# A decoder layer: batch 1 is normalized and projected while batch 0's projections are still being rotated, and a bank of the maxima holds batch 0's rotated sums

## The chip, the cores and the metric

The kernel runs on one core of one Trainium2 chip. The metric is device microseconds of one execution; of several runs the median counts, and lower is better.

## What is computed

A decoder layer in float32 on 8 batches of 512 tokens with 256 channels, each part on the normalized state and added to it:

```python
x = x + self_attention(layernorm(x))          # causal, 16 heads of 16, rotary on half of each head
x = x + cross_attention(layernorm(x), ctx)    # 16 heads, masked keys
x = x + mixture(layernorm(x))                 # 8 experts; each takes its 512 highest-scored tokens
```

In the self attention, queries and keys of a batch are a projection of the normalized state (256 to 2 x 128 rows each), and the rows that carry positions are turned: `q*cos + swapped(q)*sin`.

## The kernel before

**Turns and groups.** The function `attention` works in 16 turns: turn t below 8 is the self attention of batch t, then come the cross attentions. A turn has 4 groups of 4 heads, a group 16 score tiles. The function `program` writes one list of steps for all engines, each put at a due time; each engine runs down the list and does what is its own in it. The order of every engine, and of SP's DMA queue, is therefore fixed ahead of time, and semaphores do the rest. What is due before the first scores is a prologue that takes place once.

**Steps of a turn.** `ln` (statistics, VectorE, line 901), `norm` (reciprocal deviation in six small linked operations, GpSimd, line 488 and `deviation`, line 466), `scale` (the normalization itself, GpSimd, line 491 and `normalize`, line 475), `xt` (two transposes on TensorE; ScalarE writes a rounded high part, line 835, VectorE the rest, line 954), then four `qk` projections: query and key, each in two halves of 128 rows, six matmuls each (line 597 in `three`). Of these, batch 0's second query half and second key half are turned by VectorE alone (lines 958 to 972: product with the cosine, shuffle, product with the sine, sum, cast to the high part, difference). All others are begun by VectorE (lines 979 and 980) and finished by GpSimd (`rotate`, lines 521 and 522; `split_qk`, lines 482 and 483). `stack` then copies high and low parts by three DMAs for each projection into `qst` and `kst`, which hold the operands of the scores (SP, line 389): twelve DMAs of 256 KB for a turn. Which parts may be written when is kept by `q_pool`, `q_vector` and `stacked`.

**The maxima.** Before a group's scores come its `p1` steps: 16 products of queries and keys (TensorE, line 667) into three banks `ps_p1` in turn, of which VectorE takes row maxima (line 940). TensorE turns them (`mt`, line 732), VectorE negates them (line 1005), and SP copies them into a row of `qst` (`shift`, line 399). With that row the score products `st` (line 647) come out shifted, and ScalarE takes the exponential (line 823). The maxima of a group are due 29 score tiles before it, so batch 1's projections, due in the same stretch, stand between them in the list.

**The prologue.** Weights are folded and turned in the banks `ps_p1`, `ps_st` and `ps_o`; ScalarE writes the constants of both buffers of `qst` and `kst` (`clear`, line 791; the second buffer at line 868). VectorE and ScalarE run pieces of the list between the preparations: `first`, `second`, `third` and `fourth` on VectorE, `first` and `scores` on ScalarE. On VectorE the statistics of batch 1 are taken out of the list and put ahead (line 1065). The values `v` of batches 0 and 1 are copied from the bank by VectorE (line 994), those of the cross attentions by ScalarE (line 851).

**Banks.** Projections, transposes and other short results alternate between the two banks of `ps_m`. The n-th waits until the (n-2)-th has been read, by VectorE (`m_free`) or by ScalarE (`h_done`), as `evicted` says.

Of the kernel before, what the change touches and what calls it, by code (L numbers as in the profile page):

```python
# [4 lines left out]
F32 = mybir.dt.float32  # L5
# [39 lines left out]
def is_cross(t):  # L45
    return t >= B
# [17 lines left out]
def by_scalar(s):  # L64

    return s[0] == "xt3" or (s[0] in ("qk", "v") and is_cross(s[1]) and (s[0] == "v" or s[2] == 0))
# [7 lines left out]
def program():  # L74
# [3 lines left out]
    def put(u, *step):  # L78
        at.setdefault(u, []).append(step)
# [17 lines left out]
    for t in range(TURNS):  # L97
# [3 lines left out]
        put(far - 4 if t == 1 else far + 10, "ln", t)  # L101
        put(far - 4 if t == 1 else far + 13, "norm", t)
# [3 lines left out]
        for i in range(4):  # L106
            at_qk = far + ((19, 36, 43, 50) if t == 1 else (35, 43, 51, 59))[i]
            put(at_qk, "qk", t, i // 2, i % 2)
            put(at_qk + 2, "rotate", t, i // 2, i % 2)
            put(at_qk + 4, "split_qk", t, i // 2, i % 2)  # L110
            put(far + (65, 66, 75, 76)[i], "stack", t, i // 2, i % 2)
        put(near + 11, "v", t, 0)
# [55 lines left out]
def attention(nc, x_in, x1, x_out, table, dram, ident, identb, logits):  # L168
    ctx = ExitStack()
    with ctx:  # L170
# [3 lines left out]
        def sem(n):  # L174
            return ctx.enter_context(nc.semaphore(n))
# [110 lines left out]
        q_vector = sem("q_vector")  # L286
        stacked = sem("stacked")
# [161 lines left out]
        def _(pool):  # L449
# [35 lines left out]
            def run(steps):  # L485
                for s in steps:
# [4 lines left out]
                    elif kind == "scale":  # L491
# [298 lines left out]
        def _(act):  # L790
# [26 lines left out]
            def step(s):  # L817
# [7 lines left out]
                elif kind == "pv" and s[2:] == (TT - 1, GH - 1):  # L825
# [4 lines left out]
                    nc.scalar.activation(oraw[:, :], ps_o[:, :], ACT.Copy).then_inc(o_raw, 1)  # L830
                elif high_first(s):
# [14 lines left out]
                    elif kind == "v":  # L846
                        t = s[1]
                        act.wait_ge(pv_done, GROUPS * (t - 1))
# [18 lines left out]
            nc.scalar.activation(wo[:, 0, :, :], wc_raw.rearrange("p (a c) -> p a c", a=KT), ACT.Copy).then_inc(prep_hi, 1)  # L867
            clear(1)
            for s in STEPS[first:scores]:
                step(s)  # L870
# [11 lines left out]
        def _(dve):  # L882
# [15 lines left out]
            def run(steps):  # L898
                for s in steps:
# [26 lines left out]
                    elif kind == "p1":  # L926
# [12 lines left out]
                        else:  # L939
                            nc.vector.tensor_tensor_reduce(out=bank, in0=bank, in1=tri[:, S - keys:S], scale=1.0, scalar=-3.0e38,  # L940
                                                           op0=ALU.add, op1=ALU.max,
                                                           accum_out=mx[:, g % 2, at:at + 1]).then_inc(max_done, 1)
                    if kind == "rest":
                        s = s[1:]
                        kind = s[0]
                    elif kind not in M_KINDS or high_first(s):
                        continue
# [8 lines left out]
                    elif kind == "qk":  # L956
                        t, side, r = s[1:]
                        if turned_by_vector(s):
                            a, b = xres[:, 0:2, :], xres[:, 2:4, :]
                            a, b = (v.rearrange("p a c -> p (a c)") for v in (a, b))  # L960
                            if side == 0:
                                dve.wait_ge(rope_loaded, 16)
                            nc.vector.tensor_tensor(out=a, in0=bank, in1=cosb, op=ALU.mult)
                            ins = nc.vector.stream_shuffle(b, bank, [i ^ 8 for i in range(32)])
                            ins.then_inc(m_free, 1)
                            dve.wait_ge(m_free, FREED[s] + 1)
                            link(nc.vector.tensor_tensor(out=b, in0=b, in1=sinb, op=ALU.mult))
                            link(nc.vector.tensor_tensor(out=a, in0=a, in1=b, op=ALU.add))
                            link(nc.vector.tensor_copy(qk_h[:, side, r, :], a))
                            nc.vector.tensor_tensor(out=qk_l[:, side, r, :], in0=a, in1=qk_h[:, side, r, :].bitcast(F32),  # L970
                                                    op=ALU.subtract).then_inc(q_vector, 1)
                            dve.wait_ge(q_vector, side + 1)
# [12 lines left out]
                    elif kind == "v":  # L985
                        t = s[1]
                        if t == 0:
                            dve.wait_ge(pool_prep, 3)
# [40 lines left out]
            statistics = [("ln", 1)]  # L1029

# [34 lines left out]
            run(statistics)  # L1065
            run(STEPS[second:third])
            dve.wait_ge(small_loaded, 80)
            run([s for s in STEPS[third:fourth] if s not in statistics])
# [696 lines left out]
```

## Time and profile before

| | us |
|---|---|
| median of 3 runs (1238.74 to 1241.83) | 1239.3 |
| profiled execution | 1239.75 |
| its span, first to last instruction | 1238.0 |
| TensorE busy | 1134.5 (92%) |
| VectorE busy | 967.8 (78%) |
| ScalarE busy | 720.3 (58%) |
| GpSimd busy | 584.9 (47%) |
| mean granted clock of TensorE | 0.955 of full speed |

The rows come from one profiled execution. A row of the timeline has its start and length in us, engine, line, operation, tile written and tiles read, count, and in brackets the engine's idle time before it with what ended that. `ps_p` is `ps_p1`; PE is TensorE, DVE VectorE, ACT ScalarE, POOL GpSimd, and SPq the DMA issues of SP. A line in a row is one of the kernel before.

### The profile page before, as it was taken

What the parts mean: (1) busy time and instruction counts of PE and PEld (TensorE: products, weight loads), DVE (VectorE), ACT (ScalarE), POOL (GpSimd) and SP (SyncE); (2) the same over time, 40 slices, a digit from 0 to 9 for tenths busy, and PEclk for the clock granted to TensorE, in tenths of its full rate; (3) what the DMA queues carried; (4) which work ended last, traced back from release to release, by engine and by line L of the source; (5) the groups of instructions that cost most, each with busy time, mean ns of one, the idle gap of its engine ahead of it and who ended that gap; (6) DMA issues with size and microseconds to landing.
All of it is one profiled execution on the core that took longest, in us unless ns stands there. A gap on an engine that the chain in (4) does not pass through costs nothing. (4 is left out here: it accounts for less than half of the span.)

```text
span 1238.0 us, 21965 instructions
## 1 busy us (share of the span) xinstructions
PE 1134.5 (92%) x7659; PEld 673.0 (54%) x7662; DVE 967.8 (78%) x2620; ACT 720.3 (58%) x1459; POOL 584.9 (47%) x676
## 2 busy tenths in 40 slices
PE   5599999999999999999999999999998539999997
PEld 2354546555555554545445445454343317988896
DVE  6678888888888788888888888888881577666653
ACT  6026555555555656677777777767666124566553
POOL 4666675866759553426363535350303104354524
PEclk9669999999999999999999999999999658999999
DMA  5541534515345253343534252414101515444413
GB/s 176 120 90 49 121 80 106 108 53 120 86 114 119 96 138 88 88 112 83 123 92 105 86 109 81 103 52 104 52 14 40 197 13 164 129 112 112 112 27 35
DMA packets 89328, 117.91 MB, mean 95 GB/s; under 512 B 12065, under 2 KB 59105, under 8 KB 89090
## 3 DMA queue, kind: packets, MB, share of 16 engines
q1 hardware_dynamic: 83074, 107.97, 33.8%
q0 software_dynamic: 6144, 8.52, 4.1%
q8 instruction: 63, 1.03, 0.4%
q14 instruction: 47, 0.39, 0.1%
HBM read 48.63 MB, written 16.91 MB: 53 GB/s over the span
## 5 line engine op out<-in xcount | busy, mean ns | idle before, releaser
L823 ACT ACTIVATE probs<-ps_st 128x512 f32<-128x512 f32 (+3 forms) x1024 | 476.6, 519 | 252.6 <-PE ps_st L647 248.3
L667 PE MATMUL ps_p<-kst,qst 63*128 63x512 f32 (+3 forms) x1024 | 372.1, 429 | 14.5 <-DVE mx L940 13.0
L647 PE MATMUL ps_st<-qst,kst 64*128 64x512 f32 (+3 forms) x1024 | 362.8, 420 | 9.5 <-ACT probs L823 8.5
L938 DVE TENSOR_REDUCE mx<-ps_p 128x1 f32<-128x512 f32 x512 | 325.3, 681 | 58.7 <-PE ps_p L667 57.8
L647 PEld LDWEIGHTS ps_st<-qst,kst 64*128 64x128 f32 x1024 | 166.2, 186 | 264.1 <-ACT probs L823 216.4
L940 DVE CUSTOM_DVE_ANT_0 ps_p<-ps_p,tri 128x128 f32<-128x128 f32 (+3 forms) x512 | 239.2, 512 | 16.5 <-PE ps_p L667 14.4
L628 PE MATMUL ps_o<-probs,vals 128*32 128x512 f32 (+3 forms) x2048 | 232.6, 527 | 0.0
L667 PEld LDWEIGHTS ps_p<-kst,qst 63*128 63x128 f32 x1024 | 169.4, 187 | 29.5 <-DVE mx L940 21.4
L468 POOL TENSOR_SCALAR lnw<-mv 128x4 f32<-128x4 f32 x24 | 5.0, 210 | 283.1 <-DVE mv L917 282.9
L533 POOL TENSOR_SCALAR_AFFINE_SELECT probs<-probs 128x512 f32<-128x512 f32 x128 | 79.5, 635 | 103.4 <-ACT probs L823 103.4
L1267 POOL DMA_INDIRECT out_dram<-moe_part,moe_ids x32 | 58.7, 1834 | 75.5 <-DVE moe_part L1686 69.1
L1358 PE MATMUL moe_ps_h<-moe_tok_h,moe_w 128*128 128x512 f32 x256 | 92.0, 407 | 1.3 <-DVE moe_tok_l L1626 0.6
L1461 ACT ACTIVATE moe_relu<-moe_ps_h,moe_b 128x512 f32<-128x512 f32 x64 | 44.1, 689 | 67.9 <-PE moe_ps_h L1358 66.9
L1371 PE MATMUL moe_ps_y<-moe_w,moe_hid_h 128*128 128x256 f32 x448 | 82.9, 284 | 0.0
L477 POOL TENSOR_SCALAR xn<-xin,mv,lnw 128x256 f32<-128x256 f32 x64 | 79.0, 1244 | 1.7
L597 PE MATMUL ps_m<-xt_h,wqk 128*128 128x512 f32 x192 | 75.8, 438 | 3.5 <-DVE xt_l L954 3.0
L628 PEld LDWEIGHTS ps_o<-probs,vals 128*32 128x32 f32 x2048 | 40.5, 108 | 69.6 <-issue 63.0
L1258 POOL DMA_INDIRECT moe_tok<-rows_with_scores,moe_ids x32 | 37.1, 1159 | 83.8 <-DVE moe_ids L1609 76.5
L1661 DVE TENSOR_TENSOR moe_hid_l<-moe_relu,moe_hid_h 128x512 fp32r<-128x512 f32 x60 | 41.5, 692 | 42.4 <-ACT moe_hid_h L1464 42.3
L1371 PEld LDWEIGHTS moe_ps_y<-moe_w,moe_hid_h 128*128 128x128 f32 x448 | 72.4, 191 | 3.5
L940 DVE DVE_READ_ACCUMULATOR2_ANT mx<- 128x1 f32 x512 | 70.7, 138 | 0.0
L1371 PE MATMUL moe_ps_y<-moe_w,moe_hid_l 128*128 128x256 f32 x224 | 63.3, 283 | 0.0
(259 smaller groups left out, 1945.9 us busy)
## 6 DMA issues: line engine op xcount, KB each, us to landing
qst<-qk_h SPq DMA_DIRECT2D x64, 256.0 KB, 4.7
kst<-qk_h SPq DMA_DIRECT2D x64, 256.0 KB, 5.0
qst<-qk_l SPq DMA_DIRECT2D x32, 256.0 KB, 5.4
kst<-qk_l SPq DMA_DIRECT2D x32, 256.0 KB, 5.2
moe_w1r<-in_w_dram SPq DMA_DIRECT2D x8, 1024.0 KB, 5.1
moe_w2r<-in_w_dram SPq DMA_DIRECT2D x8, 1024.0 KB, 9.3
xin<-in_x_dram SPq DMA_DIRECT2D x8, 512.0 KB, 3.8
xres<-in_x_dram SPq DMA_DIRECT2D x8, 512.0 KB, 4.0
```

What stands on the lines that cost most here:

```text
L477: last = nc.gpsimd.tensor_scalar(out=xn[:, t, :], in0=x[:, t, :], scalar1=mv[:, i, t, 0:1], scalar2=lnw[:, i, 1, t:t + 1], op0=ALU.subtrac ...
L533: nc.gpsimd.affine_select(out=own, in_=own, compare_op=ALU.is_ge, fill=0.0, base=0, pattern=[[0, GH], [1, P]], channel_multiplier=-1).then ...
L597: last = nc.tensor.matmul(out, c if x_first else a, a if x_first else c, start=(n == 0), stop=(n == 3 * KT - 1))
L628: last = nc.tensor.matmul(ps_o[32 * j:32 * j + 32, lo:S], vals[:, t % 2, kt, at:at + 32], probs[:, kt, j, 0:S - lo], start=(kt == 0), stop ...
L647: last = nc.tensor.matmul(out, kst[rows, t % 2, pair, kt * P:(kt + 1) * P], qst[rows, t % 2, pair, lo:S], start=True, stop=not masked)
L667: last = nc.tensor.matmul(ps_p1[:, i % 3, 0:keys], qst[rows, t % 2, pair, qt * P:(qt + 1) * P], kst[rows, t % 2, pair, 0:keys], start=True ...
L823: nc.scalar.activation(probs[:, kt, j, 0:n], ps_st[:, i % 2, 0:n], ACT.Exp, scale=float(DH) ** -0.5).then_inc(exp_done, 1)
L938: nc.vector.tensor_reduce(mx[:, g % 2, at:at + 1], bank, AX.X, ALU.max).then_inc(max_done, 1)
L940: nc.vector.tensor_tensor_reduce(out=bank, in0=bank, in1=tri[:, S - keys:S], scale=1.0, scalar=-3.0e38, op0=ALU.add, op1=ALU.max, accum_ou ...
L1267: nc.gpsimd.indirect_dma_start(out=out[:, :], out_offset=bass.IndirectOffsetOnAxis(ap=ids[:, e, c:c + 1], axis=0), in_=part[:, e % 2, c, : ...
L1358: last = nc.tensor.matmul(ps_h[:, i % 2, :], w1[:, q, wp, k, ft * P:(ft + 1) * P], xp[:, q, k, :], start=(n == 0), stop=(n == 3 * KT - 1))
L1371: last = nc.tensor.matmul(ps_y[:, c, 0:C], hid(xp, e, ft)[:, at], w2[:, q, wp, ft, :], start=(ft == 0 and n == 0), stop=(ft == FT - 1 and ...
```

## The change

Statistics, deviation and scale of batch 1 move ahead in the list: `ln` and `norm` now stand around batch 0's first projection, and `scale`, still after its fourth, is done by VectorE instead of GpSimd. Batch 1's second projection is due right after the first, ahead of all products for the maxima. In batch 0's two rotations on VectorE the product with the cosine and the sum go to a bank of `ps_p1` instead of an SBUF tensor, ScalarE makes the high part, and the difference becomes a step of its own, `turn_low`, one projection later. Batch 0's values are copied by ScalarE. ScalarE writes the second buffer's constants after batch 1's transposes instead of before batch 0's projections. No other function is touched; the search of the experts' thresholds is as it was.

```diff
 def by_scalar(s):
-    return s[0] == "xt3" or (s[0] in ("qk", "v") and is_cross(s[1]) and (s[0] == "v" or s[2] == 0))
+    return s[0] == "xt3" or (s[0] == "v" and (is_cross(s[1]) or s[1] == 0)) or (s[0] == "qk" and is_cross(s[1]) and s[2] == 0)
...
-        put(far - 4 if t == 1 else far + 10, "ln", t)
-        put(far - 4 if t == 1 else far + 13, "norm", t)
+        put(far - 30 if t == 1 else far + 10, "ln", t)
+        put(far - 28 if t == 1 else far + 13, "norm", t)
         put(far - 4 if t == 1 else far + 15, "scale", t)
...
-            at_qk = far + ((19, 36, 43, 50) if t == 1 else (35, 43, 51, 59))[i]
+            at_qk = far + ((19, 20, 43, 50) if t == 1 else (35, 43, 51, 59))[i]
...
+        if t == 0:
+            put(far + 52, "turn_low", 0)
+            put(far + 61, "turn_low", 1)
...
-                    elif kind == "scale":
+                    elif kind == "scale" and s[1] != 1:
...
+                elif turned_by_vector(s):
+                    side, r = s[2:]
+                    act.wait_ge(q_sum, side + 1)
+                    nc.scalar.activation(qk_h[:, side, r, :], ps_p1[:, side, :], ACT.Copy).then_inc(q_high, 1)
...
-                        act.wait_ge(pv_done, GROUPS * (t - 1))
+                        if t == 0:
+                            act.wait_ge(pool_prep, 3)
+                        else:
+                            act.wait_ge(pv_done, GROUPS * (t - 1))
...
+            second = STEPS.index(("xt", 1, 1)) + 1
+            for s in STEPS[first:second]:
+                step(s)
             clear(1)
-            for s in STEPS[first:scores]:
+            for s in STEPS[second:scores]:
                 step(s)
...
+                    elif kind == "turn_low":
+                        side = s[1]
+                        dve.wait_ge(q_high, side + 1)
+                        nc.vector.tensor_tensor(out=qk_l[:, side, 1, :], in0=ps_p1[:, side, :], in1=qk_h[:, side, 1, :].bitcast(F32),
+                                                op=ALU.subtract).then_inc(q_vector, 1)
+                    elif kind == "scale" and s[1] == 1:
+                        dve.wait_ge(pool_chain, 12)
+                        dve.wait_ge(m_ready, M[("xt", 0, 1)] + 1)
+                        for tt in range(TT):
+                            last = nc.vector.tensor_scalar(out=xn[:, tt, :], in0=xin[:, tt, :], scalar1=mv[:, 0, tt, 0:1],
+                                                           scalar2=lnw[:, 0, 1, tt:tt + 1], op0=ALU.subtract, op1=ALU.mult)
+                        last.then_inc(xn_ready, 1)
...
-                            a, b = xres[:, 0:2, :], xres[:, 2:4, :]
-                            a, b = (v.rearrange("p a c -> p (a c)") for v in (a, b))
+                            a, b = ps_p1[:, side, :], xres[:, 2 * side:2 * side + 2, :].rearrange("p a c -> p (a c)")
                             if side == 0:
                                 dve.wait_ge(rope_loaded, 16)
+                                dve.wait_ge(prep_raw, 3)
                             nc.vector.tensor_tensor(out=a, in0=bank, in1=cosb, op=ALU.mult)
...
-                            link(nc.vector.tensor_tensor(out=a, in0=a, in1=b, op=ALU.add))
-                            link(nc.vector.tensor_copy(qk_h[:, side, r, :], a))
-                            nc.vector.tensor_tensor(out=qk_l[:, side, r, :], in0=a, in1=qk_h[:, side, r, :].bitcast(F32),
-                                                    op=ALU.subtract).then_inc(q_vector, 1)
-                            dve.wait_ge(q_vector, side + 1)
+                            nc.vector.tensor_tensor(out=a, in0=a, in1=b, op=ALU.add).then_inc(q_sum, 1)
...
-            statistics = [("ln", 1)]
...
-            run(statistics)
             run(STEPS[second:third])
             dve.wait_ge(small_loaded, 80)
-            run([s for s in STEPS[third:fourth] if s not in statistics])
+            run(STEPS[third:fourth])
```

## Rows read from the trace of the kernel before

**Rows 1.** The page: busy time of each engine over the span.
```profile
PE 1134.5 (92%) x7659; PEld 673.0 (54%) x7662; DVE 967.8 (78%) x2620; ACT 720.3 (58%) x1459; POOL 584.9 (47%) x676
```

**Rows 2.** Busy time of two stretches; columns as in the first line.
```profile
core 0: us, PE busy (x) PEld busy (x) DVE busy (x) ACT busy (x) POOL busy (x), PEclk, DMA share, GB/s
...
78.00:90.00 12.00, 11.97 (x47) 7.31 (x50) 10.50 (x44) 6.32 (x14) 3.34 (x6) 0.50 0.83 177
90.00:930.00 840.00, 821.83 (x5670) 429.13 (x5662) 723.73 (x2010) 542.90 (x1179) 424.52 (x520) 1.00 0.38 92
```

**Rows 3.** Timeline: ScalarE's first exponentials.
```profile
78.98 1.26 ACT L823 ACTIVATE probs<-ps_st 128x512 f32<-128x512 f32 x2 [22.82 <-PE ps_st L647]
```

**Rows 4.** Timeline: SP's issues of batch 0's stack, first, seventh and last.
```profile
34.18 1.24 SPq L389 DMA_DIRECT2D qst<-qk_h  x2
...
41.65 0.53 SPq L389 DMA_DIRECT2D kst<-qk_h  x1
...
44.80 0.66 SPq L389 DMA_DIRECT2D kst<-qk_h  x1
```

**Rows 5.** Busy time of the stretches of the stack (columns as in rows 2).
```profile
42.00:44.00 2.00, 0.00 (x0) 0.00 (x0) 1.58 (x5) 0.00 (x0) 1.67 (x5) 0.97 0.85 208
44.00:50.00 6.00, 0.43 (x2) 0.46 (x3) 0.00 (x0) 0.00 (x0) 5.23 (x6) 0.63 1.07 209
50.00:52.00 2.00, 1.51 (x8) 1.10 (x6) 0.61 (x1) 1.05 (x2) 0.00 (x0) 0.50 0.05 8
```

**Rows 6.** Timeline: batch 1's scale, transposes and first projection, then the first maxima.
```profile
44.59 4.84 POOL L477 TENSOR_SCALAR xn<-xin,mv,lnw 128x256 f32<-128x256 f32 x4
...
49.57 1.94 PE L690 MATMUL ps_m<-ident,xn 128*128 128x128 f32 x8 [7.95 <-POOL xn L477]
...
53.08 0.77 PE L597 MATMUL ps_m<-xt_h,wqk 128*128 128x512 f32 x1 [1.57 <-DVE xt_l L954]
...
55.91 0.47 PE L667 MATMUL ps_p<-kst,qst 63*128 63x128 f32 x2
```

**Rows 7.** Timeline: the first reduction, batch 1's second and third projections.
```profile
57.26 0.29 DVE L940 CUSTOM_DVE_ANT_0 ps_p<-ps_p,tri 128x128 f32<-128x128 f32 x1
...
59.28 0.69 DVE L979 TENSOR_TENSOR ocomp<-ps_m,late 128x512 f32<-128x512 f32 x1 [1.42 <-PE ps_m L597]
...
62.79 0.80 PE L597 MATMUL ps_m<-xt_h,wqk 128*128 128x512 f32 x1
...
65.76 0.69 DVE L979 TENSOR_TENSOR rope<-ps_m,late 128x512 f32<-128x512 f32 x1 [1.80 <-PE ps_m L597]
```

**Rows 8.** Timeline, VectorE: batch 1's last statistics; sum and difference of batch 0's rotation.
```profile
26.91 0.38 DVE L917 BATCH_NORM_AGGREGATE mv<-stats 128x2 f32<-128x6 f32 x4
...
30.58 1.67 DVE L968 TENSOR_TENSOR xres<-xres 128x512 f32<-128x512 f32 x1
...
33.05 1.66 DVE L970 TENSOR_TENSOR qk_l<-xres,qk_h 128x512 fp32r<-128x512 f32 x1
```

**Rows 9.** Timeline, GpSimd: end of its first rotation; a later one, up to the next.
```profile
32.81 1.34 POOL L483 TENSOR_TENSOR qk_l<-rope,qk_h 128x512 fp32r<-128x512 f32 x1
...
57.45 1.27 POOL L521 TENSOR_TENSOR rope<-rope,late 128x512 f32<-128x512 f32 x1 [8.03 <-DVE rope L980]
...
62.12 1.26 POOL L521 TENSOR_TENSOR ocomp<-ocomp,late 128x512 f32<-128x512 f32 x1
```

**Rows 10.** One line: VectorE's normalization of the last turn; ns minimum, median, maximum.
```profile
L923 DVE TENSOR_SCALAR xn<-xres,mv,lnw x4: 408/410/412, 967.4 to 968.3; 128x256 f32<-128x256 f32 x4
```

**Rows 11.** Timeline, GpSimd: the six operations of a later deviation, first and last.
```profile
88.37 0.20 POOL L468 TENSOR_SCALAR lnw<-mv 128x4 f32<-128x4 f32 x1 [1.22 <-DVE mv L917]
...
90.61 0.20 POOL L473 TENSOR_TENSOR lnw<-lnw 128x4 f32<-128x4 f32 x1
```

**Rows 12.** Timeline, TensorE: the maxima of groups 0, 2 and 4 are turned.
```profile
74.33 0.38 PE L732 MATMUL ps_m<-ident,mx 128*16 128x128 f32 x1
...
97.36 0.28 PE L732 MATMUL ps_m<-ident,mx 128*16 128x128 f32 x1
...
121.90 0.28 PE L732 MATMUL ps_m<-ident,mx 128*16 128x128 f32 x1
```

More of the change, by code:

```diff
@@ L286, in attention @@
         q_vector = sem("q_vector")
+        q_sum = sem("q_sum")
+        q_high = sem("q_high")
         stacked = sem("stacked")
@@ L958, in run @@
                         if turned_by_vector(s):
-                            a, b = xres[:, 0:2, :], xres[:, 2:4, :]
-                            a, b = (v.rearrange("p a c -> p (a c)") for v in (a, b))
+                            a, b = ps_p1[:, side, :], xres[:, 2 * side:2 * side + 2, :].rearrange("p a c -> p (a c)")
                             if side == 0:
                                 dve.wait_ge(rope_loaded, 16)
+                                dve.wait_ge(prep_raw, 3)
                             nc.vector.tensor_tensor(out=a, in0=bank, in1=cosb, op=ALU.mult)
-                            ins = nc.vector.stream_shuffle(b, bank, [i ^ 8 for i in range(32)])
-                            ins.then_inc(m_free, 1)
+                            nc.vector.stream_shuffle(b, bank, [i ^ 8 for i in range(32)]).then_inc(m_free, 1)
                             dve.wait_ge(m_free, FREED[s] + 1)
                             link(nc.vector.tensor_tensor(out=b, in0=b, in1=sinb, op=ALU.mult))
-                            link(nc.vector.tensor_tensor(out=a, in0=a, in1=b, op=ALU.add))
-                            link(nc.vector.tensor_copy(qk_h[:, side, r, :], a))
-                            nc.vector.tensor_tensor(out=qk_l[:, side, r, :], in0=a, in1=qk_h[:, side, r, :].bitcast(F32),
-                                                    op=ALU.subtract).then_inc(q_vector, 1)
-                            dve.wait_ge(q_vector, side + 1)
+                            nc.vector.tensor_tensor(out=a, in0=a, in1=b, op=ALU.add).then_inc(q_sum, 1)
                         elif not is_cross(t):
@@ L986, in run @@
                         t = s[1]
-                        if t == 0:
-                            dve.wait_ge(pool_prep, 3)
                         if t >= 2:
```

## The prediction

> **What bounds the kernel now.** I read the page first and then the table of stretches, to see which stage can give time back at all. TensorE is busy 92% of the span [rows 1], but that is an average: from 90 to 930 us it is busy 821.83 of 840 us at full clock [rows 2], and whatever starts that stretch sooner ends the program sooner, if nothing in it holds a time of its own. All edits lie ahead of it, in the first 79 us, so the question is what sets the moment of the first exponential. ScalarE waits 22.82 us for it, until 78.98 [rows 3], and what it waits for is the chain of batch 0's maxima.
>
> The timeline shows that chain in three pieces. First the stack: twelve DMAs of 256 KB, issued by SP from 34.18 (when GpSimd ends its first rotation) to 45.46 [rows 4]. The DMA engines are at a share of 1.07 until 50.0 us with one dip to 0.85, and 0.05 of the next 2 us makes 0.1 us more [rows 5]; so the stack ends at 50.1 and is a transfer limit, counted from its first issue. Second, TensorE's order: the first product for the maxima (line 667) stands behind the transposes of batch 1 and behind its first projection. GpSimd normalizes batch 1 only after its second rotation, from 44.59 for 4.84 us; the transposes start at 49.57, the projection at 53.08, the first product at 55.91 [rows 6]. By then the stack has been there for over 5 us. Third, from 55.91 to the first exponential VectorE reduces the products, and each of batch 1's other three projections stands in TensorE's order ahead of more of them, so that VectorE runs dry behind each. For the third projection TensorE starts at 62.79 and VectorE, after 1.80 us of waiting, takes it up at 65.76 [rows 7].
>
> **The change, part by part.** The title speaks of maxima and of a search of thresholds; no line of the search is in the diff, and I cost that at nothing.
>
> VectorE's two rotations of batch 0. Sum, cast and difference go from 30.58 to 34.71, 4.13 us, the sum alone 1.67 and the difference 1.66 [rows 8]. The sum now lies in a PSUM bank, the cast is ScalarE's, and the difference is taken one step later. An operation of VectorE on 128x512 with a PSUM input takes 0.69 [rows 7], so 1.38 is left of 4.13: 2.75 us saved for each rotation, 5.5 for both (ends: nothing, if PSUM does not help, and this). It lies beside the stack's transfer, and only lets the parts behind it be in time. Why the SBUF forms are slow is in the same rows: the difference that starts at 33.05 ends at 34.71, and GpSimd's subtraction, which began before it at 32.81, ends at 34.15 [rows 8, 9].
>
> The scale of batch 1 goes from GpSimd (4.84 us) to VectorE. The nearest row is the same instruction at the end of the attention, 410 ns for one [rows 10], so 1.6 us for four. It could be slower here because GpSimd rotates meanwhile; the upper bound is that each of the four sits out one GpSimd operation of 1.27 us [rows 9], 5.1 us more; a gain is excluded, since the work is new to VectorE. I take 1.6, and let the upper end be a rival. In that row's stage GpSimd is idle, so this choice is the least certain of the list.
>
> The Trainium skill, page "SBUF — State Buffer", section "Who interferes with whom", speaks against this part: VectorE and GpSimd share a port pair that one of them holds for a whole instruction, and a tensor_scalar between SBUF tensors can need it, while the same page frees an instruction with one SBUF input from it. By that rule the PSUM sum gains what I said and the scale may pay the upper bound; the difference ending 0.56 us after GpSimd's subtraction agrees with the rule. Without the rule the scale costs 1.6 us.
>
> GpSimd computes the deviation of batch 1 before its first rotation instead of after the second. Six small operations take 2.44 us from 88.37 to 90.81 where nothing disturbs them [rows 11]. They begin when the statistics are there, 26.91 + 0.38 = 27.29 [rows 8], and end at 29.8. Queued behind them are the first rotation, the first stack and with it all twelve DMAs. So the rotation begins at 29.9, later than now; but VectorE's sums no longer contend with it, and the clean one lasts 57.45 to 62.16, or 4.71 us [rows 9]. It ends at 34.6, against 34.15: the stack starts 0.45 us later. This is the one cost on the path.
>
> The stack. SP's order is as before, so the first issue is at 34.6. The later pieces are ready in time: VectorE's first at about 33.2; GpSimd's second at 34.6 + 4.7 = 39.3, or 40.6 if the scale's four operations delay it, against 41.65 [rows 4]; VectorE's second at about 38, or 43 by the upper bound. The first six DMAs keep the engines busy to 43.3, nine to 47. So the dip of 0.4 us goes, and the end stays at 50.1 + 0.45 - 0.4, with the semaphore some 0.4 later: **50.6 us**, ends 50.0 and 52.0 (DMAs a tenth slower). The next input and the key mask are issued earlier, but behind the twelve on the same queue.
>
> ScalarE takes two casts and the four copies of batch 0's values, and writes the constants of buffer 1 after all that. The operation in [rows 3] is 0.63 us for 128x512, so casts and copies are under 2.6 us, and four times 128x2048 are under 10.1; begun at about 40, that ends before 51. It waits first for each sum, then for the values; queued behind are batch 1's casts and the constants. The cover is the 22.82 us of idle; if it were gone, the exponentials would wait for the rest of the ten. Cost: nothing.
>
> Batch 1's projections. VectorE frees the bank of the third projection of batch 0 at about 32.6 and that of the fourth at 34.4; TensorE makes the values by 38, ScalarE empties them by 38.3, and the normalized batch is there at 37.5. Transposes to first projection took 3.5 us (49.57 to 53.08) [rows 6], so the first begins at 41 and, with at most 2.97 us for each as in [rows 7], the two are done at 47. TensorE then idles until the stack has landed, and VectorE has read both banks by 48.5. So the first product moves from 55.91 to 50.6: **5.3 us**.
>
> Inside the maxima stage, the first two projections' rotations (a product of 0.69 and a shuffle that I take as long, 1.38 each) and the wait for the second, 1.42 [rows 7], are gone. From first product to VectorE's third projection it was 9.85 us. Now: 0.5 to the first reduction (an estimate: a product of 0.47 for two [rows 6]); then what ran from the first reduction at 57.26 to TensorE's turn to the third projection at 62.79, 5.53 us, less 1.38 and 1.42, so 2.73; and 2.97 for the projection (62.79 to 65.76): 6.2 us. From there the order is the old one. **3.7 us** more. The first exponential comes 9.0 us sooner, at 70.0. GpSimd's splits of batch 1 wait for the stack as before, end at 54.4 and are wanted at 56.8.
>
> Does the rest follow? Maxima of group 0 are turned at 74.33, of group 2 at 97.36, of group 4 at 121.90 [rows 12]: 11.5 us a group in the stretch that has half clock [rows 2], 12.3 in the next. So the low clock costs that stretch nothing visible, and where it ends in the new one changes little; I allow 1.5 us both ways.
>
> Sum: 1239.75 (profiled execution; span 1238.0 and 1.75 around it) - 5.3 - 3.7 = 1230.75. The median of the runs is 0.45 under that execution, so **1230.3 us**.
>
> **The rivals.** (A) The scale pays the port: normalized at 42.6, projections done at 52. The first reduction comes at 53.5, not 51.1. 2.4 us of 9.0 are lost, **1232.7**. For it: the 1.66 us rows. Against: VectorE's four are issued back to back, and GpSimd has only some of its operations left.
>
> (B) Only the start moves: TensorE, at half clock after its idle, still keeps VectorE dry as long as before in the maxima stage. 5.3 us gained, **1234.5**. Against: one projection and two rotations have left the stage.
>
> (C) The change does not do what it says for the end: the first exponential comes sooner, but a wait for batch 1's stack or values takes it back within two groups, **1239**. Against: those follow the same order at the same distance.
>
> (D) Slower: ScalarE's constants, now written from about 40 on, share SBUF with the stack's DMAs and stretch these. They price the gain away once the stack ends after 59.6 rather than 50.6, so if the DMAs lose over a third of their rate for the whole of 16 us; with half the rate, 1.0 share to 0.5, the end would be near 65.6 and the time **1245**. Against: the constants overlap only half of the transfer. By the same section of the page "SBUF — State Buffer" of the Trainium skill DMAs and engines never contend, which would strike this rival out; the two stretches of [rows 5] that hold the transfer have no ScalarE work in them, so they can't show it.
>
> **How the numbers follow.** Chances: forecast 0.62, A 0.15, B 0.12, C 0.06, D 0.05. The low end is 1230.3 less 1.5 (the third projection at full clock) and 1.5 (the steady stretch): 1227. The high end takes in A and B: 1235.5. About 0.3%, or 3.7 us, is what a measurement can tell from none; faster is forecast, A and B, 0.89, same is C, slower is D.
>
> **What would show it.** Right: the first product near 50.6, right behind the last stack DMA; SP's first stack issue near 34.6; VectorE's sum at 0.7 us; two projections done before the first product; the first exponential near 70. A step is wrong if SP's first issue is later than 35.5, if the four scales take over 3 us, or if the DMA share in 36 to 50 us falls below 1. The prediction is wrong if the first exponential comes 9 us sooner and the end does not.

## The result and the profile after

The changed kernel takes **1234.33 us** (median of 14 runs, 1232.67 to 1236.68), the kernel before 1238.74 (14 runs beside them): a ratio of 0.997 [0.996, 0.998]. It is faster, by 4.4 us of the medians where 9 were forecast; that is 0.4% of the time, clear of the interval but small. The profiled execution took 1233.17 us, its span 1231.4.

The first piece is the front. The rows are from the timeline of the kernel after, GpSimd, VectorE, SP and TensorE (L475 is the deviation, L528 the rotation, L998 the sum, L970 the scale, L396 the stack, L352 the next input, L674 the products for the maxima):

```profile
25.17 0.38 DVE L934 BATCH_NORM_AGGREGATE mv<-stats 128x2 f32<-128x6 f32 x4
25.75 0.19 POOL L475 TENSOR_SCALAR lnw<-mv 128x4 f32<-128x4 f32 x1 [6.28 <-DVE mv L934]
28.27 1.63 POOL L528 TENSOR_TENSOR rope<-rope,late 128x512 f32<-128x512 f32 x1
28.78 0.70 DVE L998 TENSOR_TENSOR ps_p<-ps_p,xres 128x512 f32<-128x512 f32 x1
33.37 1.24 SPq L396 DMA_DIRECT2D qst<-qk_h  x2
34.54 4.04 DVE L970 TENSOR_SCALAR xn<-xin,mv,lnw 128x256 f32<-128x256 f32 x4
38.72 1.94 PE L697 MATMUL ps_m<-ident,xn 128*128 128x128 f32 x8 [4.43 <-DVE xn L970]
41.20 3.70 ACT L801 ACTIVATE kst<-zero 128x2048 fp32r<-128x2048 f32 x2
41.64 0.61 SPq L396 DMA_DIRECT2D kst<-qk_h  x1
43.68 0.41 SPq L352 DMA_DIRECT2D xin<-in_x_dram  x1
47.06 0.40 PE L604 MATMUL ps_m<-xt_h,wqk 128*128 128x512 f32 x1
51.40 0.77 PE L674 MATMUL ps_p<-kst,qst 63*128 63x128 f32 x3 [3.94 <-DMA kst<-qk_h]
```

Against [rows 4, 6, 8]: the sum is down from 1.67 to 0.70 us, both projections of batch 1 are done by 47.5, TensorE then stands 3.94 us, and its first product comes straight behind the last stack DMA, at 51.40 instead of 55.91. The moment at which batch 1's statistics end differs by over 2 us between executions of one kernel, so all that follows is counted from there (27.29 before, 25.55 after). So counted, SP's first stack issue moved from 6.89 to 7.82, the first product from 28.62 to 25.85. (VectorE computes these statistics right behind the same operation in both kernels, so they are a fair point to count from.)

The second piece is the maxima stage (timeline: VectorE's first reduction, its third projection, ScalarE's first exponential):

```profile
51.87 0.30 DVE L957 CUSTOM_DVE_ANT_0 ps_p<-ps_p,tri 128x128 f32<-128x128 f32 x1 [3.03 <-PE ps_p L674]
57.84 0.69 DVE L1005 TENSOR_TENSOR rope<-ps_m,late 128x512 f32<-128x512 f32 x1 [1.88 <-PE ps_m L604]
71.21 1.26 ACT L830 ACTIVATE probs<-ps_st 128x512 f32<-128x512 f32 x2 [20.16 <-PE ps_st L654]
```

From the first product to the third projection it is now 6.44 us, against 9.85 by [rows 6, 7]; to the first exponential 19.81, against 23.07. The exponential comes 45.66 us after the statistics instead of 51.69, so 6.0 us sooner.

The third piece is the rest. From the first exponential to the end of the span the kernel before took 1159.02 us and the changed one 1160.19, though no function in it was touched. The table of stretches shows where, with the long one that answers to [rows 2], and the last output products of the cross attention (columns as there); first the kernel after:

```profile
90.00:930.00 840.00, 821.15 (x5645) 428.45 (x5645) 718.68 (x1991) 544.68 (x1182) 424.69 (x519) 1.00 0.37 91
...
473.50:477.50 4.00, 4.00 (x15) 2.24 (x18) 1.82 (x4) 1.33 (x4) 0.64 (x1) 0.57 0.01 2
951.50:955.00 3.50, 3.50 (x19) 3.50 (x18) 0.69 (x1) 0.00 (x0) 0.00 (x0) 0.51 0.00 0
```

and the kernel before:

```profile
874.50:878.50 4.00, 3.87 (x16) 1.04 (x16) 2.54 (x6) 0.96 (x3) 3.56 (x7) 0.57 0.00 0
959.50:963.00 3.50, 3.43 (x27) 2.96 (x27) 1.46 (x3) 0.00 (x0) 0.00 (x0) 1.00 0.00 0
```

The column to read is the granted clock, the third from the end. The mean of 90 to 930 us is 1.00 in both, and hides that each kernel has one short stretch at half of full speed (1.2 of 2.4 GHz) in it. The one at 951.5 in the kernel after has no counterpart: the same products, begun at 959.06 in the kernel before, run there at 1.00. From the last turned maxima to the last normalization it is 38.01 us after, 36.50 before: these 1.5 us are given back at the very end of the attention in this pair of profiles.

### The profile page after: what moved, and what is told of

The parts are those of the page before. It is cut to its first block and busy times, and to the rows that moved or that the text cites. A ratio compares the mean times of both kernels' runs of the same rounds, so it can differ in the third digit from the quotient of the medians.

```text
span 1231.4 us, 21964 instructions
## 1 busy us (share of the span) xinstructions
PE 1132.5 (92%) x7659; PEld 672.9 (55%) x7662; DVE 965.3 (78%) x2618; ACT 722.9 (59%) x1465; POOL 579.6 (47%) x672
## 5 line engine op out<-in xcount | busy, mean ns | idle before, releaser
L674 PE MATMUL ps_p<-kst,qst 63*128 63x512 f32 (+3 forms) x1024 | 372.3, 431 | 17.0 <-DVE mx L957 11.5
L674 PEld LDWEIGHTS ps_p<-kst,qst 63*128 63x128 f32 x1024 | 170.4, 188 | 30.6 <-DVE mx L957 19.0
L475 POOL TENSOR_SCALAR lnw<-mv 128x4 f32<-128x4 f32 x24 | 4.7, 197 | 289.3 <-DVE mv L934 289.2
L484 POOL TENSOR_SCALAR xn<-xin,mv,lnw 128x256 f32<-128x256 f32 x60 | 72.7, 1224 | 1.6
```

Source lines behind the costliest of these rows:

```text
L484: last = nc.gpsimd.tensor_scalar(out=xn[:, t, :], in0=x[:, t, :], scalar1=mv[:, i, t, 0:1], scalar2=lnw[:, i, 1, t:t + 1], op0=ALU.subtrac ...
L674: last = nc.tensor.matmul(ps_p1[:, i % 3, 0:keys], qst[rows, t % 2, pair, qt * P:(qt + 1) * P], kst[rows, t % 2, pair, 0:keys], start=True ...
```

## The experiments

**Does the rest hold still?** The changed kernel and the kernel before were profiled again. after_again:

> The changed kernel unaltered, for a second profile. Counted from the end of batch 1's statistics, its first profile has the first product of the maxima at 25.85 us and the first exponential at 45.66, against 28.62 and 51.69 before: 6.0 us sooner, while the runs end only 4.4 us sooner. Theory 1: what is lost after the first exponential (1.7 us between the last maxima and the end in the profiled pair) is chance of one execution; then the distances from the statistics repeat within 0.4 us and the distance from the last maxima to the end differs from the first profile's by a microsecond or more. Theory 2: the change costs that time; then both distances repeat.

before_second and before_third:

> The kernel before unaltered, for a second profile. Its first has the first exponential at 78.98 us and 36.5 us from the last maxima to the last normalization, against 38.0 in the changed kernel's profiles, where 13 of the 24 last output products ran at half clock. Theory 1: that is the phase of the clock in one execution, so this profile may show either length; and the first exponential, 5.5 to 6.5 us later than the changed kernel's 71.2 to 71.7 in most executions, comes at 77 to 78. Theory 2: the change costs those 1.5 us; then 36.5 repeats.

> As before_second, for a third profile: both theories as there.

after_again: 1235.69 us (12 runs), ratio 0.997 [0.9959, 0.9982]. Its first exponential lies 46.19 us after the statistics, 0.5 more than in the first profile, and from there to the end it took 1163.06. From the last maxima to the end the two profiles are 0.5 us apart, so neither theory's signs came whole. The kernel before took 1158.75 and 1160.34 from its first exponential on (before_second, before_third), and its length from the last maxima to the last normalization was 36.5 us in the one and 38.0 in the other: those 1.5 us occur without the change. So most of the gain at the first exponential repeats, and the length behind it is not one number. To see whether that is chance, four more profiles were taken:

> The kernel before once more, to see how long it takes from its first exponential to its end. Theory 1, the length after the first exponential depends only on how many stretches at half clock fall into it, in either kernel: anything from 1158.8 to 1163 us. Theory 2, the change itself makes it longer: below 1160.5 us here, as in the three profiles of this kernel so far.

> The changed kernel once more, from its first exponential to its end. Theory 1, only the stretches at half clock that fall into it: anything from 1158.8 to 1163 us, below 1160 in some execution. Theory 2, the change makes it longer: above 1160 us here, as in the two profiles of this kernel so far.

> The kernel before once more, the same question as in the run before_fourth. Theory 1: from 1158.8 to 1163 us after the first exponential, with one of these two repeats above 1160.5. Theory 2: below 1160.5 us in both repeats.

> The changed kernel once more, the same question as in the run after_third. Theory 1: from 1158.8 to 1163 us after the first exponential, with one of these two repeats below 1160. Theory 2: above 1160 us in both repeats.

before_fourth 1158.98, before_fifth 1158.70; after_third 1162.96, after_fourth 1162.49. Theory 2's numbers came, and theory 1's for the pairs (one above 1160.5, one below 1160) did not. But that says only that the changed kernel was longer, not why.

**The next input behind the stack.** In the kernel after, the input for turn 2 is issued at 43.68, before the stack has landed. The edit makes SP wait for it:

```diff
 def xload(t):
+    if t == 2:
+        sp.wait_ge(stacked, 16 * STACK_DMAS)
```

> The changed kernel, but SP issues batch 2's input only when batch 0's stack has landed. Theory 1: the input's 512 KB, issued at 43.68 in the midst of the stack, shares the DMA engines with it and holds back the first product; then the first product comes 23.9 to 24.4 us after the statistics instead of 25.85, and the time falls by 1.5 to 2 us against the changed kernel. Theory 2: the stack is slowed by ScalarE's constants; then the first product stays at 25.8 and the time does not change.

Measured 1232.89 us (7 runs), ratio 0.9953 [0.9937, 0.9969]. Stretches of the stack, kernel after (columns as in [rows 5]):

```profile
34.50:43.50 9.00, 3.20 (x11) 2.67 (x12) 7.25 (x10) 5.10 (x9) 3.68 (x4) 0.63 1.04 221
43.50:51.00 7.50, 3.96 (x10) 2.70 (x9) 2.70 (x6) 5.64 (x5) 4.16 (x4) 0.73 1.05 222
51.00:52.00 1.00, 0.60 (x3) 0.50 (x3) 0.13 (x1) 0.04 (x1) 0.91 (x2) 0.50 0.08 28
```

and this experiment, with its rows of the timeline for SP and TensorE:

```profile
34.50:43.50 9.00, 5.12 (x17) 4.00 (x18) 6.11 (x11) 5.86 (x6) 3.16 (x3) 0.66 1.06 220
43.50:49.20 5.70, 1.34 (x5) 0.70 (x3) 1.92 (x4) 2.53 (x2) 4.82 (x4) 0.80 1.04 202
49.20:50.20 1.00, 0.00 (x0) 0.00 (x0) 0.00 (x0) 0.00 (x0) 0.24 (x1) 0.50 0.04 6
```

```profile
33.23 1.24 SPq L398 DMA_DIRECT2D qst<-qk_h  x2
...
50.19 0.42 SPq L354 DMA_DIRECT2D xin<-in_x_dram  x1
```

```profile
50.26 0.76 PE L676 MATMUL ps_p<-kst,qst 63*128 63x128 f32 x3 [5.43 <-DMA kst<-qk_h]
```

The share falls to 0.04 at 49.2 instead of 51.0 (the share up to 51.0 holds the input's own bytes), and from the first issue to the first product it is 17.03 us instead of 18.03. But the first product came no sooner: 25.95 us after the statistics, where theory 1 had 23.9 to 24.4 and the four profiles of the changed kernel have 25.85 to 26.01. The first issue is later by as much, 8.92 instead of 7.82, as GpSimd began its deviation later and took 1.84 us instead of 1.30 for the last operation of its first rotation. So this profile does not show what the input costs, though the median of the runs fell, from 1235.69 in after_again beside it.

Nor is the shorter transfer the input's doing. delay_2, further below, issues the input as the changed kernel does, and its stack starts at the same 33.37 as in the kernel after; the first product comes 17.12 us later, at 50.49 instead of 51.40. Its rows for SP and TensorE:

```profile
33.37 1.24 SPq L396 DMA_DIRECT2D qst<-qk_h  x2
...
42.60 0.41 SPq L352 DMA_DIRECT2D xin<-in_x_dram  x1
```

```profile
50.49 3.55 PE L674 MATMUL ps_p<-kst,qst 63*128 63x128 f32 x9 [4.75 <-DMA kst<-qk_h]
```

sum_in_sbuf, further below too, has 17.08 with the input in its place. What goes with the longer transfer is something else: a packet of 8 KB for the instruction queue q14 that falls into it. DMA queues from 34.7 to 50.3 in the kernel after (packets, MB, share); in delay_2 the same window has no second line:

```profile
q1 hardware_dynamic: 2025, 3.44, 106.3%
q14 instruction: 1, 0.01, 0.2%
```

From first issue to first product it is 18.0 to 18.2 us in the nine profiles that have both the packet and the input in the transfer, 17.36 with the packet alone (between_and_late), 17.08 and 17.12 with the input alone, and 17.03 with neither. No run moves the packet on purpose, so that it costs this 1.0 us is not shown; that the input alone costs it is excluded. The rest of the excess over the forecast is in the last row of xload_late: the engines are done at 49.2, and TensorE starts at 50.26, 1.06 us later.

**ScalarE's constants back in their old place.**

```diff
-            for s in STEPS[first:second]:
-                step(s)
             clear(1)
-            for s in STEPS[second:scores]:
+            for s in STEPS[first:scores]:
                 step(s)
```

> The changed kernel, but ScalarE writes the second buffer's constants where it did before, ahead of batch 0's projections. Theory 1 (the next input slows the stack): the first product stays 25.4 to 26.0 us after the statistics, no change in time within 0.5 us. Theory 2 (the constants slow the stack): the first product comes 2 us sooner, and so does the end.

Measured 1235.19 us (10 runs), ratio 0.9967 [0.9953, 0.9981], the first product 25.90 us after the statistics (25.85 with the change). The first product does not move, and the time is within 0.5 us of after_again's 1235.69: rival D had no price. In the kernel after, ScalarE writes its 128x2048 constants from 41.20 to 48.5 and the DMA share stays at 1.05. By the Trainium skill, page "SBUF — State Buffer", section "Who interferes with whom", a DMA never contends with a compute engine; this trace, with 1.05 beside 1.07 without ScalarE's work [rows 5], agrees.

**Batch 1's second projection back among the maxima.**

```diff
-            at_qk = far + ((19, 20, 43, 50) if t == 1 ...
+            at_qk = far + ((19, 36, 43, 50) if t == 1 ...
```

> The changed kernel, but batch 1's second projection stands among the maxima's products as before. The first product stays at 25.8 us after the statistics. If the stage from there to the first exponential is shortened by the earlier projection as forecast, it takes 19.8 + 2.8 to 3.3 us (1.42 of wait and 1.38 of rotation return) and the time is 2.8 to 3.3 us longer than the changed kernel's, that is about 1 us less than the kernel before's. Rival: VectorE waits as long either way, the stage stays within 1 us of 19.8 and so does the time.

Measured 1238.75 us (12 runs), ratio 1.0003 [0.9992, 1.0014], 3.06 us more than after_again beside it. The first product stands near where it was (26.15 from the statistics), and from there to the first exponential it is 23.81 us, somewhat more than in the kernel before (23.07, and 22.82 to 22.88 in the four other profiles of it). The loss sits where the edit is: up to VectorE's third projection it is 9.92 us against 6.44 in the kernel after and 9.85 before, and from there to the first exponential 13.88, as in all three repeats of the changed kernel. So the early projection bears 3.5 us at the first exponential. It does not bear the whole change: the first product here is still 2.5 us sooner than before. That the runs nevertheless end like the kernel before's fits its profile: the first exponential is only some 1.5 us sooner than before, and what follows it took 1163.2 us, where the kernel before has 1158.7 to 1160.3.

**The rotated sum in SBUF.** Everything else as changed; the product, the cast and the difference use an SBUF tensor:

```diff
-a, b = ps_p1[:, side, :], xres[...]
+a, b = craw[:, side, :], xres[...]
```

> The changed kernel, but the rotated sums lie in an SBUF tensor instead of a bank of the maxima. If the bank only lets the parts behind it be in time, VectorE's sums take 1.3 to 1.7 us instead of 0.70, batch 1's transposes come 2 to 3 us later, the first product of the maxima stays within 0.7 us of 51.4 and the time within 0.7 us of the changed kernel's. Rival: the bank is what the gain rests on; then the first product comes 2 us or more later and so does the end.

Measured 1235.7 us (12 runs; before 1237.39), ratio 0.9979 [0.9966, 0.9993]. VectorE's two sums in the timeline:

```profile
27.41 0.69 DVE L998 TENSOR_TENSOR craw<-craw,xres 128x512 f32<-128x512 f32 x1
...
32.37 1.66 DVE L998 TENSOR_TENSOR craw<-craw,xres 128x512 f32<-128x512 f32 x1
```

The first starts while GpSimd is in the small operations of its deviation and takes 0.69 us; the second starts 0.48 us behind a subtraction of GpSimd and takes 1.66. In the kernel after the second sum, in the bank, stands behind a GpSimd operation too:

```profile
33.29 1.74 POOL L528 TENSOR_TENSOR ocomp<-ocomp,late 128x512 f32<-128x512 f32 x1
...
33.93 0.70 DVE L998 TENSOR_TENSOR ps_p<-ps_p,xres 128x512 f32<-128x512 f32 x1
```

So it takes both to make a sum slow, the neighbour and two SBUF operands; the bank saves VectorE 1.0 us for the second sum and nothing for the first. Batch 1's transposes come 1.5 us later than in the kernel after, SP's first issue too (9.33 from the statistics), and the first product 0.4 to 0.6 (26.41, against 25.85 to 26.01), behind the stack as before. At the end these runs show no price for the bank in the title: the ratio's interval overlaps the changed kernel's.

**GpSimd's deviation between its two rotations**, with the input late as above (VectorE's wait moves with it):

```diff
-        put(far - 28 if t == 1 else far + 13, "norm", t)
+        put(far - 25 if t == 1 else far + 13, "norm", t)
...
-                        dve.wait_ge(pool_chain, 12)
+                        dve.wait_ge(pool_chain, 15)
```

> The changed kernel with two edits: batch 1's deviation stands between GpSimd's two rotations instead of ahead of both, and SP issues batch 2's input when the stack has landed. If the stack's first issue and its transfer set the first product, the first issue moves from 33.2 to about 30.6 us, the first product from 51.3 to 47.5 to 48.5, and the time falls by 2.5 to 4 us against the changed kernel. Rival: GpSimd's second rotation or VectorE's scale comes late for it, and the first product stays above 50; then no more than the 1 to 2 us of the late input is gained.

Measured **1231.75 us** (6 runs), ratio 0.995 [0.9933, 0.9968], the lowest median of all, though its interval overlaps that of xload_late. Timeline, GpSimd and SP:

```profile
30.58 1.30 POOL L492 TENSOR_TENSOR qk_l<-rope,qk_h 128x512 fp32r<-128x512 f32 x1
31.97 0.19 POOL L477 TENSOR_SCALAR lnw<-mv 128x4 f32<-128x4 f32 x1
...
37.88 1.26 POOL L492 TENSOR_TENSOR qk_l<-ocomp,qk_h 128x512 fp32r<-128x512 f32 x1
```

```profile
31.91 1.23 SPq L398 DMA_DIRECT2D qst<-qk_h  x2
...
39.17 0.53 SPq L398 DMA_DIRECT2D kst<-qk_h  x1
```

SP's first issue is at 6.53 from the statistics, but the second rotation now ends at 39.14, and the seventh DMA waits for it: that is what is late next. The first product came at 49.27, 23.89 from the statistics, later than expected, since the first issue is 1.5 us later than the forecast's 30.6 (5.05 from the statistics). It is 2.0 us sooner than in the changed kernel, and as much sooner than in xload_late, which holds the input back too: so these 2.0 are the deviation's.

**Is the rest longer in itself?** Four kernels put one to four further reductions into group 0's maxima, to move the first exponential by 0.7 to 2.8 us with nothing else touched:

```diff
+                        if g == 0 and keys == S and pl == 0 and r == 0:
+                            for _ in range(1):
+                                link(nc.vector.tensor_reduce(mx[:, 0, at:at + 1], bank, AX.X, ALU.max))
```

> One more reduction of 512 columns in group 0's maxima, about 0.7 us, so the first exponential comes some 0.7 us later and nothing else is touched. Theory 3, what follows the first exponential is as long as the stretches at half clock make it, and these lie fixed against the program's start: the length after the first exponential changes by over 1 us in at least one of the four delays, falls below 1160.2 us in one, and that kernel is not slower than the changed one. Rival, the changed program itself is longer there: 1160.2 to 1163.1 us in all four, and each run slower than the changed kernel by its delay, 0.7 us here.

> Two more reductions, about 1.4 us, as in delay_1. Theory 3: the most likely of the four to fall below 1160.2 us after the first exponential, as it lies then against the start most like the kernel before. Rival: 1160.2 to 1163.1 us, and 1.4 us slower than the changed kernel.

> Three more reductions, about 2.1 us, as in delay_1. Theory 3: between the lengths of delay_2 and delay_4, or below 1160.2 us too. Rival: 1160.2 to 1163.1 us after the first exponential, and 2.1 us slower than the changed kernel.

> Four more reductions, about 2.8 us, as in delay_1. Theory 3: longer again than the shortest of the four by over 1 us. Rival: 1160.2 to 1163.1 us after the first exponential, and 2.8 us slower than the changed kernel.

Medians (10 runs each) 1234.99, 1234.7, 1232.68 and 1235.62; ratios 0.998 [0.9967, 0.9993], 0.9965 [0.9948, 0.9981], 0.9963 [0.9951, 0.9974], 0.9983 [0.9967, 0.9999]. The delay itself did not happen: the first exponential came 46.36, 46.37, 46.33 and 46.14 us after the statistics, 46.19 to 46.35 in the three repeats of the changed kernel. VectorE's timeline in delay_4 shows where the added work went:

```profile
52.63 2.86 DVE L956 TENSOR_REDUCE mx<-ps_p 128x1 f32<-128x512 f32 x4
...
57.04 0.69 DVE L1008 TENSOR_TENSOR rope<-ps_m,late 128x512 f32<-128x512 f32 x1
```

The 2.86 us of the four added reductions went into the wait for the third projection (1.88 us in the kernel after, none here) and into further gaps behind it. In delay_1 to delay_3, with TensorE at half clock from the first product to the first exponential as in the three repeats, this stage took 20.33, 20.33 and 20.45 us, and 20.33 in the repeats: up to three reductions more on VectorE cost at most 0.12, so there TensorE sets its length. (delay_4 had 7.0 us of its 20.22 at full clock and can't be set beside them.) As a test of where the program lies against the clock the four are inconclusive. For the rival they are not: the lengths after the first exponential are 1162.59, 1162.49, 1158.84 and 1158.29, and two of them are as short as in the kernel before. So the changed program, with a little more work even, need not be longer there. The stretches tell the difference; delay_1 has three short ones,

```profile
456.00:460.00 4.00, 4.00 (x15) 2.44 (x18) 1.01 (x2) 1.04 (x3) 0.34 (x2) 0.57 0.00 0
476.50:480.50 4.00, 4.00 (x15) 2.48 (x18) 1.66 (x4) 1.29 (x5) 0.63 (x1) 0.57 0.01 2
...
954.50:958.00 3.50, 3.50 (x17) 3.50 (x18) 0.64 (x1) 0.00 (x0) 0.00 (x0) 0.51 0.00 0
```

and delay_4 runs the same work at full clock, and has one elsewhere:

```profile
454.00:458.00 4.00, 4.00 (x26) 1.85 (x24) 2.68 (x6) 2.64 (x6) 1.93 (x3) 1.00 0.00 0
474.50:478.50 4.00, 4.00 (x33) 1.58 (x30) 3.85 (x8) 2.31 (x7) 0.63 (x1) 1.00 0.24 58
865.50:869.50 4.00, 4.00 (x18) 1.22 (x17) 2.75 (x6) 1.08 (x2) 3.56 (x7) 0.57 0.00 0
```

In 4 us at half clock TensorE gets through 15 matmuls in place of 26 to 33. The same reading for all 18 profiles, by the time at half clock between 100 us and 960 us (added up from the table of stretches, in steps of half a microsecond):

| time at half clock, 100 to 960 us | first exponential to end, us | profiles |
|---|---|---|
| about 3.5 | 1158.3 to 1159.0 | before (4 of its 5), delay_3, delay_4 |
| about 7 | 1160.2, 1160.3 | after, before_third |
| about 10 | 1161.5 to 1163.1 | after_again, after_fourth, xload_late, sum_in_sbuf, between_and_late, clear_early, delay_1, delay_2 |
| about 14 | 1163.0, 1163.2 | after_third, second_late |

In these profiles the length follows the clock and not the kernel. The runs agree: over the 81 runs of the kernel before that have their clock on record the mean granted clock is 0.9559 of full speed and the mean time 1238.06, over 28 of the changed one 0.9541 and 1234.82. A line through both sets with one slope and two offsets puts them 4.3 us apart at an equal clock, 1.1 us more than the 3.2 of the means. Why the changed kernel meets more of these stretches stays open: the four kernels that were to move it did not move its first exponential.

## Why the prediction was right in its direction and wrong in its size

**What held.** The first product stands right behind the last stack DMA, two projections are done before it, the sum takes 0.70 us, the deviation 2.4, and the DMA share did not fall. The stage behind the first product is shorter because a projection and two rotations left it: second_late gives 3.5 us of it back. GpSimd's deviation does delay the stack, as the one cost on the path: without it the first product is 2.0 us sooner (between_and_late).

**The first term, 5.3 us, was 2.8** (2.6 to 2.8 in the repeats). Two of its sizes failed. The stack's first issue is 0.93 later than before, not 0.45: the deviation took what was said, but GpSimd's first operation still paid 1.63 us beside VectorE's product of two SBUF tensors, where I put 1.27. And from the first issue to the first product the sum has 16.0 us, 34.6 to 50.6, where the changed kernel took 18.0 to 18.2 and none of its variants under 17.0. Of these 2.0 us, 0.6 stand in the kernel before already. I read the stack's end, 50.1, from the DMA share and allowed "some 0.4" for the semaphore; its last DMA, issued at 44.80, landed 6.3 us later, at 51.1 (4.8 us ahead of the first product, not over 5):

```profile
kst<-qk_h SPq DMA_DIRECT2D x1, 256.0 KB, 6.3
```

Another 0.4 is the dip that the sum struck out: xload_late has none and takes 17.03 all the same. The last 1.0 us is the difference between 17.0 and 18.0. "The next input and the key mask are issued earlier, but behind the twelve on the same queue" put the input at nothing, and delay_2 bears that out where no instruction packet falls into the transfer; with the packet it stays open which of the two holds the stack up. 0.5 and 2.0 make the 2.5 us missing.

**The second term, 3.7 us, was 3.3** in the profiled pair, and 2.5 in the three repeats. The third projection came as predicted (6.44 against 6.2). What is lost comes behind it, where the sum kept the old rate. From the third projection to the first exponential it is 13.9 us in every profile that has half clock there throughout (the three repeats, second_late, xload_late, clear_early, between_and_late, delay_1 to delay_3), and 12.95 to 13.36 in every one with 3.4 us or more at full clock. Table of stretches: the kernel before, the kernel after, and after_again:

```profile
55.90:79.00 23.10, 19.19 (x53) 11.53 (x52) 18.02 (x70) 0.28 (x2) 17.72 (x16) 0.65 0.08 22
```

```profile
51.40:71.20 19.80, 17.09 (x45) 10.90 (x46) 15.43 (x64) 0.00 (x0) 13.16 (x13) 0.59 0.01 2
```

```profile
51.00:70.00 19.00, 16.39 (x40) 9.90 (x40) 14.37 (x58) 0.00 (x0) 12.89 (x13) 0.50 0.01 2
```

The kernel before has full clock for 6.8 us of this stage in its first profile and 10.2 in the other four; the changed one for 3.4 in its first and none in the repeats. "From there the order is the old one" was right, and the rate was not. The changed kernel enters the stage after 3.9 to 4.8 us of idle, which is the change's own doing: TensorE is done with the projections early and waits for the stack. That this idle keeps the clock low is not shown: between_and_late idles only 1.54 us before its first product, and its mean granted clock in the stage is 0.52.

**The rest, put at nothing, took back 1.2 us in the profiled pair** and 3.0 between the means of five and four profiles. "The low clock costs that stretch nothing visible" was read from the one long stretch at its start and from a mean of 1.00 over 840 us. It was true of the start, and overlooked the short stretches behind: from the first to the last row of the table the mean length grows by 4.3 us, about 1.4 for each further stretch.

**The rivals.** The measured 1234.33 lies beside rival B's 1234.5, and inside a range whose high end was set to hold A and B; both are luck. B gains 5.3 us ahead of the stage and nothing in it, the runs show 2.8 and 3.3 and then a loss behind. Its mechanism, TensorE at half clock after its idle, was found, but for 0.7 to 0.9 us of the stage (13.88 in the repeats against 12.95 to 13.22 before) and not for all 3.7. Rival C describes none that was found: the maxima of groups 2 and 4 are turned 24.5 us apart in both kernels, without a wait for batch 1's stack or values.

**Rival A's price was half there, and cost nothing.** The four scales took 4.04 us and not 1.6, 2.4 more, so by the prediction's own sign (over 3 us) this step is wrong. The batch was normalized at 38.6, and the projections were done 3.9 us before the first product, so the stack covered it.
## What to carry to other kernels

When everything waits for a transfer, price it from its first issue to the first use, and from landings: here the share of the DMA engines alone gave a sum of 16.0 us where 17.0 to 18.2 were measured. Before a shorter transfer is put down to an edit, look for profiles without the edit that have it too: two of them took the input's price away here. Read the granted clock along the whole stretch and not as a mean, since a few short stretches at half clock were worth as much here as one of the edits. And count an edit at the front from the event that feeds it, in several profiles of both kernels, or the spread of the start and of the clock (over 2 us each) passes for the edit.

## What was not expected of the hardware

- The same twelve stack DMAs took 17.03 to 17.12 us from first issue to first use in three profiles and 18.0 to 18.2 in nine. In the nine one packet of 8 KB of the instruction queue falls into them, in the three it does not. That a further load of 512 KB is issued 1 to 2 us behind the twelve made no such difference where that packet was absent (17.03 without it, 17.08 and 17.12 with it).
- From the fall of the DMA share to the first instruction behind the semaphore it took 1.06 us in xload_late.
- With TensorE at half clock throughout the maxima stage, one to three further reductions on VectorE (0.7 us each) lengthened it by at most 0.12 us: 20.33, 20.33 and 20.45, against 20.33 without.
- Runs of one kernel differ by 4 us and more with the mean granted clock: the kernel before at 1240.6 (median of 8 runs at 0.952) and at 1236.7 (10 runs at 0.959).
